# Second-layer rounds begun four half steps earlier in a fused two-layer kernel

### What does this kernel compute?

```python
x = x + tanh(g_xattn[0]) * L0_xattn(layernorm(x), ctx, ctx, mask_ff0, Wq, bq, Wk, bk, Wv, bv)
x = x + tanh(g_ffn[0])   * L0_ffn(layernorm(x), router_w, gate_w, up_w, down_w)   # 8 experts, top-p weights
x = x + tanh(g_xattn[1]) * L1_xattn(layernorm(x), ctx, mask_bk0)
x = x + tanh(g_ffn[1])   * L1_ffn(layernorm(x), gate_up_proj, down_proj)          # 4 groups of rows
...
def L1_xattn(hidden_states, memory_tokens, memory_mask):
    scores = einsum('bsd,bmd->bsm', hidden_states, memory_tokens) / sqrt(D)
    scores = where(memory_mask[:, None, :], scores, -1e30)
    readout = einsum('bsm,bmd->bsd', softmax(scores), memory_tokens)
    return where(any(memory_mask, -1)[:, None, None], readout, 0)
def L1_ffn(x, gate_up_proj, down_proj):
    x4 = x.reshape(B, N // 4, 4, H)
    gate, up = split(einsum('bgeh,ehd->bged', x4, gate_up_proj))
    return einsum('bgei,eih->bgeh', silu(gate) * up, down_proj).reshape(B, N, H)
```

### What does the change do?

The rounds t = 1 to 7 are moved four half steps ahead, and round 0 three (its base is 261, round 1 has 264 as round 0 had before). The mask of a round is made in r = 1, and no longer in r = -2 behind the statistics. The late units take slots with one gap, in place of gaps at three places. The copies and turns of the results move with them, and the first loads of the second layer are issued one step (eight half steps) earlier.

```diff
-LATE_SLOTS = [N_UNITS + at for at in (0, 1, 2, 3, 5, 6, 9, 10)]
-Y_OUT_AT = [8 * TAIL_STEP + at for at in (26, 33, 37, 44)]
-Y_TURN_AT = [8 * TAIL_STEP + at for at in (32, 36, 38, 45)]
+LATE_SLOTS = [N_UNITS + at for at in (0, 1, 2, 3, 4, 5, 7, 8)]
+Y_OUT_AT = [8 * TAIL_STEP + at for at in (26, 30, 34, 40)]
+Y_TURN_AT = [8 * TAIL_STEP + at for at in (28, 32, 35, 41)]
...
         def late_base(t):
-            return 8 * TAIL_STEP + 4 * t
+            return 8 * TAIL_STEP + (4 * t - 4 if t else -3)
...
-                if n == TAIL_STEP - 2:
+                if n == TAIL_STEP - 3:
                     open_late()
                     for t in range(2):
                         load_late_ctx(t)
...
                     for t, r in late_at(n, i):
                         if r == -2:
                             late_stats(t, 0)
+                        elif r == 1:
                             late_masks(t)
                         elif r == -1:
                             late_norm(t, 0)
```

### What does the profiler show before the change?

One profiled execution on the slowest core, in us unless ns is written; L12 is line 12 of the kernel. 1 busy time (PEld: TensorE's weight loads), 2 busy tenths in 40 slices (PEclk: granted clock), 3 DMA queues, 4 the chain that ended last, 5 costly groups with the idle time before them and its releaser, 6 DMA issues. The chain is left out here.

```text
span 854.8 us, 30113 instructions
## 1 busy us (share of the span) xinstructions
PE 775.1 (91%) x11511; PEld 722.5 (85%) x11511; DVE 687.9 (80%) x2385; ACT 596.3 (70%) x1298; POOL 580.0 (68%) x617
## 2 busy tenths in 40 slices
PE   3457689999999999999999999999999999888886
PEld 2335579999999999989999999999999999777875
DVE  4765778888888888888888888888888886898973
ACT  3376768778787878777787878787877773454442
POOL 4374638787979797969788888888888664222321
PEclk9555689999999999999999999999999999999999
DMA  7689998879899888888997978797888764110002
GB/s 235 184 181 245 238 214 187 142 142 159 147 157 151 152 161 145 152 142 160 152 170 131 173 137 177 126 173 147 149 146 166 121 110 128 51 63 14 26 5 96
DMA packets 319540, 122.99 MB, mean 144 GB/s; under 512 B 274716, under 2 KB 312612, under 8 KB 319396
## 3 DMA queue, kind: packets, MB, share of 16 engines
q1 hardware_dynamic: 318656, 120.53, 73.0%
q10 hardware_dynamic: 740, 0.54, 0.3%
HBM read 45.53 MB, written 8.39 MB: 63 GB/s over the span
## 5 line engine op out<-in xcount | busy, mean ns | idle before, releaser
L592 POOL TENSOR_TENSOR p_parts<-p,p_parts 128x512 f16<-128x512 f32 x256 | 296.6, 1158 | 111.2 <-ACT p_parts L707 99.2
L849 PE MATMUL psG<-xT,w_gu 128*128 128x128 f16 x3072 | 193.5, 220 | 7.4 <-DVE th_ga_h L1287 7.0
L584 POOL TENSOR_TENSOR hp_lo<-th_ga_h,hp_hi 128x512 f16<-128x512 f32 x136 | 157.6, 1159 | 57.3 <-ACT hp_hi L729 54.0
L849 PE MATMUL psU<-xT,w_gu 128*128 128x128 f16 x3072 | 193.4, 220 | 1.4 <-DVE th_ga_h L1295 1.3
L849 PEld LDWEIGHTS psG<-xT,w_gu 128*128 128x128 f16 x3072 | 176.4, 98 | 12.0 <-DVE th_ga_h L1287 9.9
L849 PE MATMUL psY<-w_dn,hp_hi 128*128 128x256 f16 x1024 | 181.7, 273 | 0.8 <-POOL hp_lo L584 0.8
L849 PEld LDWEIGHTS psU<-xT,w_gu 128*128 128x128 f16 x3072 | 176.7, 98 | 3.1 <-DVE th_ga_h L1295 2.6
L707 ACT ACTIVATE p_parts<-p 128x512 f16<-128x512 f32 x256 | 160.5, 627 | 6.5 <-DMA p_turn<-p_parts 5.7
L1211 DVE CUSTOM_DVE_ANT_0 ps<-ps,mask_in 128x256 f32<-128x256 f32 x256 | 104.2, 448 | 57.1 <-PE ps L849 56.6
L849 PE MATMUL psY<-w_dn,hp_lo 128*128 128x256 f16 x512 | 139.5, 273 | 0.0
L699 ACT ACTIVATE p<-psT,exp_bias 128x256 f32<-128x256 f32 x256 | 107.3, 472 | 41.1 <-DVE exp_bias L1215 33.4
(11 more groups left out here) (180 smaller groups left out, 1093.5 us busy)
## 6 DMA issues: line engine op xcount, KB each, us to landing
mask_in<-in_mask_Bx2048x_ff SPq DMA_DIRECT2D x32, 256.0 KB, 3.2
part_scratch<-parts SPq DMA_DIRECT2D x16, 384.0 KB, 4.0
q_stack<-part_scratch SPq DMA_DIRECT2D x62, 96.0 KB
k_stack<-part_scratch SPq DMA_DIRECT2D x62, 96.0 KB
stage<-in_L_ffn_gate_w SPq DMA_DIRECT2D x8, 512.0 KB, 4.9
stage<-in_L_ffn_up_w SPq DMA_DIRECT2D x8, 512.0 KB, 4.6
stage<-in_L_ffn_down_w SPq DMA_DIRECT2D x8, 512.0 KB, 4.8
p_turn<-p_parts SPq DMA_TRANSPOSE x256, 3.7
```

Source lines behind the costliest of these rows:

```text
L584: pool.tensor_tensor(hp_lo[:, u % 2, :], hb32[:, u % 2, :], hp_hi[:, u % 2, :], ALU.subtract).then_inc(s["h_split"], 1)
L592: pool.tensor_tensor(p_parts[:, g % 4, 1, :, :], p32[:, g % 2, :, :], p_parts[:, g % 4, 0, :, :], ALU.subtract).then_inc(s["plo_done"], 1)
L849: return pe.matmul(out_, lhsT, rhs, start=start, stop=stop, skip_group_check=shares_bank)
```

### How long did it take before?

| what | value |
|---|---|
| median of 3 runs | 853.85 us (850.92 to 854.37) |
| profiled execution, its own time | 856.54 us |
| profiled execution, span | 854.8 us |
| TensorE matmul busy | 775.1 us (91%) |
| VectorE busy | 687.9 us (80%) |
| ScalarE busy | 596.3 us (70%) |
| GpSimd busy | 580.0 us (68%) |

### Did it help?

The kernel needs nearly the same time, 0.37% less.

| | kernel before | changed kernel |
|---|---|---|
| median of 10 runs | 853.73 us (850.92 to 854.37) | 850.42 us (849.99 to 852.59) |
| ratio | | 0.9963, 95% interval 0.9950 to 0.9975 |
| profiled execution, its own time | 856.54 us | 850.16 us |
| profiled execution, span | 854.8 us | 848.4 us |

What follows compares the result with a forecast made beforehand. TensorE was taken to set the pace first, TensorE and VectorE beside expert units, and a chain of small steps towards the end. Terms: -9.5 + 4.4 - 0.4 = -5.5 us, giving 848.4 us, range 844.5 to 852.0.

Steps and rivals of the forecast that it cites:

- The end gets shorter by 9.5 us: From half step 288's gate to the last late pair's gate: eight half steps replace twelve, saving 9.5 us of 32.0 us.
- The first four half steps: First four of the eight half steps from half step 288's gate, with two units and one round: 12.5 us.
- the last four: Last four half steps before the last late pair's gate, with one unit and the gap: an estimated 10 us.
- The chain of the last round can't be shortened: Before the last late pair's gate: the last round's read, statistics, norm, turn and split can't be shortened.
- The wait of turns for the norm: TensorE's wait for the norm stays at 5.3 us over seven rounds.
- The moved round costs 4.4 us in front: Where TensorE is full: three turns, a half turn and two passes like the read's add about 4.4 us.
- The router collision: Half steps 260 to 268: round 0 meets the last pair's router (psM, VectorE); 6 us lost, 857 us; slower chance 0.07.
- The masks' move is worth 0.4 us: Masks' move takes 0.42 us off the way to one gate product, puts it before another; counted 0.4 us gain.

### Why was the prediction right, and where its terms were off?

In what follows, half steps are the places of the list that every engine walks through, late units the second layer's feed-forward units, "front" the way from half step 256 to 282, where the first late unit starts, and "end" what lies behind it. The main cause of the gain: the half steps between late units were gaps in which TensorE had little to do and waited for a round's small steps, and two of the three gaps are closed. With the rounds moved ahead and the gaps left open the kernel took 853.5 us, ratio 0.9996 (0.9980 to 1.0011) to before; with the gaps closed as well it took 850.4 us, ratio 0.9963. In the traces, counted from the same piece of work in both, closing them is worth 3.9 us. It can't be done alone: in the order before, the last units would have to run on rounds that TensorE makes only later in its own queue. (That order was not tried.)

The prediction was 848.4 us, in a range from 844.5 to 852.0; measured were 850.4 us, a gain of 3.3 us and not 5.5. The gain is 0.37%, within the 0.5% that was given a chance of 0.31; the likelier case by the prediction, a gain of more than 0.5% (0.62), did not come.

- *The end gets shorter by 9.5 us, because eight half steps replace twelve.* The size held, the reason in part. From the gate of half step 288 to that of the last pair of late units the time fell from 32.0 to 21.9 us, 10.1 us less. With the rounds moved and all twelve half steps kept it took 26.05 us: 6.0 us come from the work that left, 4.2 us from closing the two gaps. The first four half steps took 12.0 us (12.5 forecast) and the last four 9.9 us (10 forecast). From the first late unit to the end it is 10.3 us less.
- *The chain of the last round can't be shortened.* This held: the last pair's gate waits 0.42 us for the last split before and after. The wait of turns for the norm did not stay at 5.3 us, as was said with it: after 700 us it is 4.0 us.
- *The moved round costs 4.4 us in front, where TensorE is full.* This is the term that failed. The way from half step 256 to 282 grew by 6.25 us. I took the price of the round from its TensorE time alone, and even that was too high: 4.4 us is a sum of row lengths, and rows overlap (the read of 1.08 us at 805.86 us is followed by the next row at 806.77, 0.91 us later). TensorE's busy time in front grew by 2.85 us only. Of the growth, 1.70 us come from the meeting of round 0 with the router of the last pair in half step 267: with round 0's norm, turn and split one half step later the front took 85.3 in place of 87.0 us. That the remaining 4.55 us are close to the forecast 4.4 is luck. In the kernel without the meeting 2.66 us of them lie in half steps 260 to 268, where TensorE is full, and 1.76 us in 268 to 272, where TensorE is busy for 12.89 of 17.57 us and VectorE for 16.69. VectorE has a part in the price: with the masks of seven rounds left out, 0.42 us each, the front was 1.1 us shorter by one trace, all ahead of half step 272.
- *The router collision was the way to a slower kernel.* It was named, with 6 us at worst, and left out of the sum; it was real and cost 1.7 us. I had it cost some 1.5 us at every unit from half step 260 to 268. TensorE's wait of 1.9 us for the sums costs nothing by itself: with down products put into it the wait was 0.22 us and the front still 86.97 us. What costs is on ScalarE: the copy of the turned rows stands ahead of the first late weight cut, so that the cut is late, VectorE idles 1.58 us for it, and the next gate product makes TensorE wait for 2.42 us in place of 1.39 in the kernel before. With the cut ahead of the copy the front was 1.48 us shorter and this wait 1.93 us, while the wait for the sums stayed at 1.89 us.
- *The masks' move is worth 0.4 us.* No more than that can be seen: alone it gave a ratio of 0.9992 (0.9977 to 1.0007), and put back in the changed kernel 0.9960 against 0.9963. (The one trace with it alone has 0.8 us less than that of before from half step 256 on.) What it does is to let rounds 0 and 1 lie three half steps apart with one mask buffer.

Counted from half step 256, the terms add up: +4.55 for the round (what is left of the front's growth without the collision), +1.70 for the collision, -10.32 for the end, in sum -4.07 us. The medians say -3.3 us, with an interval of about 2.1 to 4.3 us (0.25% to 0.5% of 853.7 us), which the traces' figure lies in.

The Trainium skill says on its page "Perfetto Trace Analysis" (section Optimization Strategy) that one should find the gaps of the engine that matters, see which semaphore each waits on, and make that dependency start sooner or end faster. The gap of 1.9 us behind the router's sums is such a gap, and here the runs showed it to be worth nothing, while the same look at VectorE's gap of 1.58 us led to the cause.

The best kernel of the study delays round 0's norm, turn and split by one half step and makes a round's scores ahead of the previous round's turn. It took 846.3 us, ratio 0.9901 (0.9882 to 0.9920) to before, beside 850.6 us for the changed kernel on the same chip. It shows that the change left a further 3.3 us by the traces, 4.3 us by the medians, in the order of work inside half steps.

### What carries over to other kernels?

Moving a piece of work out of a thin stretch into a full one pays only if the thin stretch is then closed; price the two halves apart, and look for the gaps in the schedule that must go with it. Price the moved work by the distance from one row's start to the next, not by the rows' lengths, which overlap. Price the full stretch on every engine with a queue, and follow what stands behind the moved steps in each queue: the cost of a collision may come out on an engine other than the one whose wait the profile names. When two traces of a small change are compared, count from the same piece of work in both, since here 2.3 us of the 6.4 us between two spans lay ahead of the change.

### What did the runs show that was not expected?

The stretch behind the common piece of work repeats much better than the whole. From half step 256 to the end the changed kernel took 145.87 us in two profiled executions, and the kernel with the turn behind the down products 145.86 us, while the start of half step 256 itself lay between 699.67 and 705.64 us over the profiled executions. The 40.70 and 40.69 us from half step 240 to 256, in the kernel before and the changed one, agree as closely. So a difference of 0.3 us in this part seems to be readable from one trace, though the kernel before has one trace only; the medians, of 4 to 12 runs, have intervals of 2 to 4 us.
